# DLRM tower: all selected and gathered rows go through HBM, and the product's PSUM buffers are regrouped

**Profiler page.** How to read it: one execution, slowest core, us unless ns; L and a number is a source line. 1 busy time by engine, 2 the same in 40 slices (tenths; PEclk the granted TensorE clock), 3 DMA queues, 4 the chain that set the end, 5 groups by cost and what they waited for, 6 DMA issues and landing times.

```text
span 567.8 us, 8591 instructions
## 1 busy us (share of the span) xinstructions
PE 476.2 (84%) x3208; PEld 236.7 (42%) x3208; DVE 344.5 (61%) x576; ACT 219.2 (39%) x313; POOL 318.2 (56%) x280
## 2 busy tenths in 40 slices
PE   3997953778698899999999998999999990079996
PEld 1453521445355555555555432544444440024343
DVE  5684714335555758676778069787878872026782
ACT  2222201101211232122211187787877871036773
POOL 6788778778778878787788777777300000000000
PEclk9999985998799899999999999999999997558999
DMA  7669849999699665555552467786753222022000
GB/s 238 130 139 190 136 81 137 128 117 70 182 111 145 162 143 138 149 137 148 141 136 69 96 150 148 167 166 144 161 120 91 60 68 52 31 39 33 4 1 0
DMA packets 66641, 64.68 MB, mean 114 GB/s; under 512 B 12594, under 2 KB 54792, under 8 KB 64966
## 3 DMA queue, kind: packets, MB, share of 16 engines
q1 hardware_dynamic: 57464, 54.02, 46.1%
q0 software_dynamic: 8704, 8.93, 9.8%
q10 hardware_dynamic: 432, 1.19, 0.7%
HBM read 43.31 MB, written 14.57 MB: 102 GB/s over the span
## 4 chain that ended last, share of the span: by engine, by line
PE 59%; SPq 14%; DMA 10%; issue 8%; ACT 4%; DVE 4%; DVEq 0%; ACTq 0%
PE work L599 27%; PE work L633 19%; DMA table<-tbl 8%; SPq L265 5%; PE hid L652 5%; SPq L247 4%; ACT onehot L417 3%; PE hid L646 3%; PE turn L613 2%; DVE onehot L516 2%; SPq L231 1%; SPq L249 1%; DMA flat_parts<-h 1%; PE work L581 1%; PE hid L660 1%
## 5 line engine op out<-in xcount | busy, mean ns | idle before, releaser
L378 POOL DMA_INDIRECT emb<-tbl,idx x272 | 317.5, 1167 | 85.7 <-issue 82.6
L599 PE MATMUL work<-onehot,parts 125*64 125x512 bf16 x2256 | 259.5, 391 | 38.7 <-DVE onehot L501 30.2
L516 DVE TENSOR_TENSOR onehot<-onehot 128x1024 f32<-128x1024 f32 x120 | 147.0, 1225 | 89.4 <-ACT onehot L417 80.8
L599 PEld LDWEIGHTS work<-onehot,parts 125*64 125x64 bf16 x2256 | 137.0, 113 | 154.0 <-ACT stage L402 39.6
L633 PE MATMUL work<-moved,w_sb 39*128 39x512 f32 x512 | 134.4, 643 | 37.7 <-issue 31.3
L501 DVE TENSOR_SCALAR onehot<-ids_all,row_of 125x1024 bf16<-125x1024 f16 x384 | 156.8, 479 | 1.7 <-PE work L599 1.6
L417 ACT ACTIVATE onehot<-work 128x1024 f32<-128x1024 f32 x128 | 125.3, 1022 | 65.9 <-PE work L633 62.1
L402 ACT COPY stage<-work 128x512 f32<-128x512 f32 x44 | 25.7, 584 | 172.7 <-PE work L599 170.0
L633 PEld LDWEIGHTS work<-moved,w_sb 39*128 39x128 f32 x512 | 44.8, 192 | 100.0 <-issue 66.1
L484 DVE TENSOR_TENSOR table<-table,parts 125x512 f32<-125x512 f32 (+1 forms) x22 | 16.3, 739 | 107.4 <-ACT parts L391 107.4
L391 ACT CAST parts<-table 125x512 bf16<-125x512 f32 (+1 forms) x22 | 14.4, 656 | 78.2 <-DMA table<-tbl 78.2
(11 more groups left out here) (24 smaller groups left out, 51.8 us busy)
## 6 DMA issues: line engine op xcount, KB each, us to landing
ids_all<-ids_fp SPq DMA_DIRECT2D x21, 512.0 KB, 5.4
moved<-rows_dram SPq DMA_DIRECT2D x32, 256.0 KB
rows_dram<-stage SPq DMA_DIRECT2D x22, 256.0 KB
rows_dram<-turned_sb SPq DMA_DIRECT2D x20, 256.0 KB, 3.3
emb<-tbl,idx POOLq DMA_INDIRECT x272, 4.3
moved<-turned_sb SPq DMA_DIRECT2D x102, 32.0 KB, 8.5
table<-tbl SPq DMA_DIRECT2D x14, 224.0 KB
moved<-stage SPq DMA_DIRECT2D x88, 32.0 KB
```

Of the source, the lines that this page charges most:

```text
L378: nc.gpsimd.indirect_dma_start(emb[:, q % EMB_IN, f, h, :], None, tables[f][:], bass.IndirectOffsetOnAxis(ap=idx[:, 2 * q + h, f:f + 1], a ...
L516: nc.vector.tensor_tensor(whole, first, squares[:, n % SQ_IN, :], ALU.add).then_inc(added, 1)
L599: last = nc.tensor.matmul(work[E * h:E * (h + 1), u % 4, :], parts[:, k % TABLES_IN, part, c * E:(c + 1) * E], onehot[0:ROWS, n % RING, h ...
```

**Timings so far.**

| what | before |
|---|---|
| median of 3 runs | 572.03 us |
| profiled execution, its own time | 569.56 us |
| its span | 567.8 us |
| PE busy | 476.2 us (84%) |
| DVE busy | 344.5 us (61%) |
| POOL busy | 318.2 us (56%) |
| ACT busy | 219.2 us (39%) |
| chain that ended last, PE's share | 59% |
| same chain, SyncE's queue | 14% |
| same chain, DMA | 10% |

**Task.**

```python
e = jnp.stack([tbl_0[ids[:, 0]], ..., tbl_38[ids[:, 38]]], axis=1)     # 2048 x 39 x 64, f32
delta = jnp.einsum('uf,bfe->bue', inner_w, e)                          # inner_w: 128 x 39
z = jnp.sum(delta * delta, axis=-1)                                    # 2048 x 128
h = jnp.concatenate([z, dense_ctx], axis=1)                            # 2048 x 144
h = jnp.maximum(h @ W_top1 + b_top1, 0.0)                              # 2048 x 512
h = jnp.maximum(h @ W_top2 + b_top2, 0.0)                              # 2048 x 256
y = h @ W_top3                                                         # 2048 x 1
```

**Modification.** Three things are changed. All picked and turned values are stored to `rows_dram` and read from there: pairs 0 and 1 in blocks of fields between the units, the gathered fields of pairs 6 and 7 (`LATE`) in pieces of 16, 8 or fewer fields and the one that is left over. The product has three PSUM buffers of two banks; ACT squares in place in PSUM (chunk 0 straight into the heap), DVE adds from PSUM, and a buffer is free when its add is done. One bank holds the MLP and one the turns; the last pair's MLP uses banks of the product as well. Besides, the turns stand at other places in the schedule, the 16 stacking transfers are spread over eight tables, and two first loads and a cast are moved.

```diff
@@ -20,15 +20,17 @@
 
 TURN = 4
 TURN_BEHIND_UNIT = {3: (0, 0), 5: (0, 1), 7: (0, 2), 9: (0, 3), 10: (0, 4),
-                    12: (1, 0), 14: (1, 1), 17: (1, 2), 19: (1, 3), 20: (1, 4),
-                    22: (2, 0), 24: (2, 1), 26: (2, 2), 28: (2, 3), 29: (2, 4),
-                    31: (3, 0), 33: (3, 1), 34: (3, 2), 36: (3, 3), 37: (3, 4),
-                    39: (4, 0), 41: (4, 1), 42: (4, 2)}
-TURN_IN_SLOT = {(0, 1): (4, 3), (0, 2): (4, 4), (0, 5): (5, 0),
-                (1, 1): (5, 1), (1, 5): (5, 2), (2, 0): (5, 3), (2, 1): (5, 4), (2, 5): (6, 0),
-                (3, 1): (6, 1), (3, 4): (6, 2), (4, 0): (6, 3), (4, 1): (6, 4), (4, 4): (7, 0),
-                (5, 0): (7, 1), (5, 4): (7, 2), (5, 7): (7, 3), (6, 0): (7, 4)}
-STRAIGHT = (0, 1, 7)
+                    12: (1, 0), 14: (1, 1), 16: (1, 2), 18: (1, 3), 19: (1, 4),
+                    21: (2, 0), 23: (2, 1), 25: (2, 2), 27: (2, 3), 28: (2, 4),
+                    30: (3, 0), 31: (3, 1), 33: (3, 2), 35: (3, 3), 36: (3, 4),
+                    37: (4, 0), 38: (4, 1), 40: (4, 2), 42: (4, 3), 43: (4, 4)}
+TURN_IN_SLOT = {(0, 0): (5, 0), (0, 4): (5, 1), (1, 0): (5, 2), (1, 4): (5, 3), (1, 5): (5, 4),
+                (2, 1): (6, 0), (2, 5): (6, 1), (3, 1): (6, 2), (3, 5): (6, 3), (3, 6): (6, 4),
+                (4, 2): (7, 0), (4, 6): (7, 1), (5, 2): (7, 2), (5, 6): (7, 3), (5, 7): (7, 4)}
+FIELDS_READ = ((0, 8, 8), (8, 16, 16), (16, 21, 21))
+GATHERED_READ = {7: 0, 12: 1}
+LATE = (6, 7)
+LATE_IN_SLOT = {(5, 0): (6, (0, 1, 2, 3, 4)), (6, 0): (7, (0, 1)), (6, 1): (7, (2, 3, 4))}
 LAYER1_IN = (2, 3)
 LAYER2_IN = (5, 6)
 LAYER3_IN = 7
...
@@ -140,14 +141,11 @@
         flat_split = h1[:].rearrange("p m b -> p (m b)").bitcast(BF16)[
             :, 2 * (DC + WC):(2 + PARTS) * (DC + WC)].rearrange("p (n x) -> p n x", n=PARTS)
 
-        work = ctx.enter_context(nc.psum_tensor("work", [P, 4, BANK], F32))
-        turn = ctx.enter_context(nc.psum_tensor("turn", [P, 2, BANK], F32))
-        hid = ctx.enter_context(nc.psum_tensor("hid", [P, 2 * BANK], F32))
-        hid2 = hid[:, 0:BANK]
-        yps = hid[:, BANK:2 * BANK]
-
-        squares = onehot_all.bitcast(F32)[:, 0:SQ_IN * CCOLS].rearrange("p (s x) -> p s x", s=SQ_IN)
-        heap = onehot_all.bitcast(F32)[:, SQ_IN * CCOLS:(SQ_IN + 1) * CCOLS].rearrange(
+        work = ctx.enter_context(nc.psum_tensor("work", [P, 2 * IN_WORK, BANK], F32))
+        turn = ctx.enter_context(nc.psum_tensor("turn", [P, BANK], F32))
+        hid = ctx.enter_context(nc.psum_tensor("hid", [P, BANK], F32))
+
+        heap = onehot_all.bitcast(F32)[:, 0:CCOLS].rearrange(
             "p (h e b) -> p h e b", h=2, e=CHUNK_E)
 
         idx_ready = sem("idx_ready")
...
@@ -204,20 +203,30 @@
         def fields_of(g):
             return range(g * TURN, min((g + 1) * TURN, NG))
 
-        def out_dmas(i):
-            return 2 * len(fields_of(i % TURNS)) if i // TURNS in STRAIGHT else 1
-
         def turns_out(i):
-            return 16 * sum(out_dmas(j) for j in range(i % TURNED_IN, i + 1, TURNED_IN))
-
-        def unit_dmas(u):
-            return 5 if u % 2 == 0 else 1
+            return 16 * (i // TURNED_IN + 1)
 
         def units_out(u):
-            return 16 * sum(unit_dmas(v) for v in range(u % STAGES, u + 1, STAGES))
-
-        def freed(n):
-            return n // CHUNKS * ADDS + max(n % CHUNKS, 1)
+            return 16 * (u // STAGES + 1)
+
+        def summed(n):
+            return n // CHUNKS * ADDS + n % CHUNKS
+
+        def delta_of(n):
+            first = 2 * (n % IN_WORK)
+            return work[:, first:first + 2, :].rearrange("u k x -> u (k x)")
+
+        def hid1_of(q, m):
+            bank = work[:, 0, :] if q == PAIRS - 1 and m >= M1 // 2 else hid[:]
+            return bank[:, m % 2 * PB:(m % 2 + 1) * PB]
+
+        def hid2_of(q, m):
+            bank = work[:, 1, :] if q == PAIRS - 1 else hid[:]
+            return bank[:, m * PB:(m + 1) * PB]
+
+        def y_of(q):
+            bank = work[:, 2, :] if q == PAIRS - 1 else hid[:]
+            return bank[0:1, 0:PB]
 
         block = ctx.enter_context(nc.Block())
...
@@ -240,61 +249,62 @@
             def keep_unit(u):
                 sp.wait_ge(unit_moved, u + 1)
                 k, g = divmod(u, 2)
-                s = u % STAGES
-                if g == 0:
-                    for h in range(2):
-                        for q in range(2):
-                            sp.dma_start(moved[UP * h + k:UP * h + k + 1, q, :, :],
-                                         stage[E * h:E * (h + 1), s, q * P:(q + 1) * P]).then_inc(unit_kept[s], 16)
-                    sp.dma_start(rows_dram[2:QH, k, :, :].rearrange("q p b -> p q b"),
-                                 stage[:, s, 2 * P:].rearrange("p (q b) -> p q b", b=P)).then_inc(unit_kept[s], 16)
-                else:
-                    sp.dma_start(rows_dram[QH:PAIRS, k, :, :].rearrange("q p b -> p q b"),
-                                 stage[:, s, :].rearrange("p (q b) -> p q b", b=P)).then_inc(unit_kept[s], 16)
+                sp.dma_start(rows_dram[QH * g:QH * (g + 1), k, :, :].rearrange("q p b -> p q b"),
+                             stage[:, u % STAGES, :].rearrange("p (q b) -> p q b", q=QH)
+                             ).then_inc(unit_kept[u % STAGES], 16)
 
             def keep_turn(q, g):
                 i = q * TURNS + g
                 sp.wait_ge(turn_copied, i + 1)
                 n = len(fields_of(g))
                 first = S + g * TURN
-                slot = i % TURNED_IN
-                if q in STRAIGHT:
-                    for h in range(2):
-                        for j in range(n):
-                            row = UP * h + first + j
-                            sp.dma_start(moved[row:row + 1, q % 2, :, :], turned_sb[E * h:E * (h + 1), slot, j, :]
-                                         ).then_inc(turn_out[slot], 16)
-                else:
-                    sp.dma_start(rows_dram[q, first:first + n, :, :].rearrange("f p b -> p f b"),
-                                 turned_sb[:, slot, 0:n, :]).then_inc(turn_out[slot], 16)
-
-            def all_turned(q):
-                for g in range(TURNS):
+                sp.dma_start(rows_dram[q, first:first + n, :, :].rearrange("f p b -> p f b"),
+                             turned_sb[:, i % TURNED_IN, 0:n, :]).then_inc(turn_out[i % TURNED_IN], 16)
+
+            def wait_turned(q, gs):
+                for g in gs:
                     i = q * TURNS + g
                     sp.wait_ge(turn_out[i % TURNED_IN], turns_out(i))
 
+            def wait_units(k, g):
+                for u in (2 * k + g, 2 * k + g - 2):
+                    if u >= 0:
+                        sp.wait_ge(unit_kept[u % STAGES], units_out(u))
+
+            def read_rows(q, f0, f1, done):
+                for h in range(2):
+                    sp.dma_start(moved[UP * h + f0:UP * h + f1, q % 2, :, :], rows_dram[q, f0:f1, E * h:E * (h + 1), :]
+                                 ).then_inc(done, 16)
+
+            def read_selected(f0, f1):
+                wait_units(f1 - 1, 0)
+                for q in range(2):
+                    read_rows(q, f0, f1, early_loaded[q])
+
+            def read_gathered(q, gs, done):
+                wait_turned(q, gs)
+                f0 = S + gs[0] * TURN
+                whole = [g for g in gs if len(fields_of(g)) == TURN]
+                f1 = f0 + TURN * len(whole)
+                if whole:
+                    read_rows(q, f0, f1, done)
+                if len(whole) < len(gs):
+                    read_rows(q, f1, F, done)
+
             def load_quarter(q, r):
-                g = q // QH
                 if r == 0:
-                    for u in range(2 * S - 2 + g, 2 * S - 5 + g, -2):
-                        sp.wait_ge(unit_kept[u % STAGES], units_out(u))
-                    if q < LATE:
-                        all_turned(q)
+                    wait_units(S - 1, q // QH)
+                    if q not in LATE:
+                        wait_turned(q, range(TURNS))
                 sp.wait_ge(delta_ready, (q - 2) * CHUNKS + (r + 1) * CQ)
                 es = slice(r * E // QUARTERS, (r + 1) * E // QUARTERS)
-                top, cut = (F, 32) if q < LATE else (S, 16)
+                top, cut = (S, 16) if q in LATE else (F, 32)
                 for h in range(2):
                     for f0, f1 in ((0, cut), (cut, top)):
                         sp.dma_start(moved[UP * h + f0:UP * h + f1, q % 2, es, :],
                                      rows_dram[q, f0:f1, E * h + es.start:E * h + es.stop, :]
                                      ).then_inc(loaded[q % 2][r], 16)
 
-            def load_late():
-                all_turned(LATE)
-                for h in range(2):
-                    sp.dma_start(moved[UP * h + S:UP * h + F, LATE % 2, :, :], rows_dram[LATE, S:F, E * h:E * (h + 1), :]
-                                 ).then_inc(late_loaded, 16)
-
             def store_y(q):
```

(138 more changed lines are left out.)

**Estimate beforehand.** Bounds: transfers and SyncE's issuing queue until about 190 us, TensorE after 327 us apart from one hole. From 570 us, minus 20 (first stage), 31 (hole) and 5 (clock), plus 17 (pairs), gives 531 us; range 510 to 550.

**Effect.** Change in run time: +3.6%.

The changed kernel takes 590.19 us, median of four runs (588.79 to 594.25); the kernel before took 570.5 us in the runs beside it. The ratio is 1.0358, with a 95% interval of 1.0281 to 1.0435: slower by 3.6%. The profiled execution took 588.8 us, its span (first to last instruction) is 587.0 us.

The account below looks back on a forecast made before the run.

Parts of the forecast that it names:

- the price of the gap: At each pair's start TensorE stalls as the first square waits for the previous fold: +2.5 us, +17 us for seven pairs.
- the hole of 31.3 us: Before pair 6's product: two 17-row transfers become 16 rows and one, issued a pair earlier, saving 31 us.
- that low clock: Behind the hole before pair 6: the granted clock of 0.61 goes with the hole, an estimated -5 us.
- The first stage: Between 40 and 200 us: one-partition transfers go, few large reads replace them; about half of 38 us TensorE idle returns, -20 us.
- The slower side: Badly spread 8-row pieces for pair 7, hole stays, first stage gains nothing, pairs take 27 us: about 590 us; chance 0.04.

**Why the prediction was wrong.**

I forecast 531 us (510 to 550), faster; the kernel became slower, 590.2 against 570.5 us.

**Main cause: a gap at each pair's start, and the fall of TensorE's clock behind it.** The batch is worked off in eight pairs of 256 rows (0 to 7), and in the changed kernel the first square of each pair is written into the one buffer (the heap) in which DVE adds up the squares. So it waits for DVE's last sum, the fold, of the pair before; TensorE has then filled its three product buffers and stands still, for 1.17 and 1.13 us at the start of pair 4. Behind five of the six gaps, at the starts of pairs 2 to 7, the granted clock was at 0.50, that is 1.2 of 2.4 GHz, for 7 to 24 us. The seven pairs behind pair 0 took 30.6 us on average, where a pair without the hole told below took 24.1 to 24.4 us before: together 45 us more. (The first of the seven had no gap; it began at the low clock that pair 0 had left.) With two heaps in turn, and nothing else changed, the gap shrank to 0.61 us (0.81 us once), the clock stayed at 1.00 from pair 2 on, a pair took 24.3 to 25.2 us, and the kernel took 557.1 us instead of 590.2. With the product's old buffers put back and all values still going through HBM it took 550.1 us. So the change was two changes: all but the buffers (the way through HBM, with the turns, stacking transfers and first loads that were moved along with it) gains about 4% (a ratio of 0.9585 to the kernel before, 0.948 to 0.9691), and the new buffers on top of it cost 36 us of span (587.0 against 551.1 us).

**The step that failed most: the price of the gap.** I saw that the first square must wait for the fold, and let this stall of TensorE cost +2.5 us a pair, +17 us for seven; it came to about 6.5 us a pair. As a gap the price was right: the one pair that ran at a clock of 1.00 took 26.7 us, 2.6 us more than before, and with the gap filled by matmuls whose result nothing uses all pairs from 2 on took 26.3 to 27.2 us, at a clock of 1.00. What I left out is that its cost doesn't end when work comes back. At the start of pair 4 eight product matmuls took 3.78 us behind the gap, against 1.92 us at the full clock. The clock's part was worth 21 us of span (587.0 to 565.9 us with the gap filled). The row for it stood in the profile before: behind the hole of 31.3 us the granted clock was 0.61 for 20 us. I took an estimated 5 us for that low clock off together with the hole, and didn't ask where else the change would let TensorE stand.

The Trainium skill describes a case like this in "TensorE: Matmul & The Clock Gate" (Part 1, the section on a second failure mode): a kernel that cycles through PSUM banks lets TensorE idle for moments between groups of matmuls, often enough that its clock swings between the two levels. The trace agrees: 0.67 to 0.89 in the mean over six of the seven pairs, 0.50 behind five of the six gaps, 1.00 from pair 2 on where they were filled.

**The first stage: -20 us forecast, +0.7 us measured.** Between 40 and 200 us I expected TensorE to get back about half of its 38 idle us, as the many transfers to single partitions go away; the first product started 0.7 us later instead. The transfers were lightened as I said (DMA share 0.71 instead of 0.88 between 40 and 200 us), and TensorE ran without a stop from 16 to 94 us. But the new reads from HBM, which I had called few and let cost nothing, stand in the one queue ahead of the table loads, and TensorE waited four times for tables, 30.7 us in all. The picks still ended some 10 us earlier than before, and a wait of 11.7 us for the last of the reads took that back. SyncE's issues and the chain in the kernel after, around the first two of the four waits:

```profile
91.34 1.52 SPq L276 DMA_DIRECT2D moved<-rows_dram  x4
...
94.27 7.34 SPq L240 DMA_DIRECT2D table<-tbl  x2
...
107.24 1.30 SPq L276 DMA_DIRECT2D moved<-rows_dram  x4
...
111.24 11.24 SPq L240 DMA_DIRECT2D table<-tbl  x2
```

```profile
95.82 13.29 DMA table<-tbl
...
117.62 15.05 DMA table<-tbl
```

Behind a group of reads, the two transfers of a table load took 7.34 and 11.24 us to be issued, and the ones that the chain waited for took 13.29 and 15.05 us, partly in the same time. With the reads moved behind the last table load (one run, 573.8 us), the four waits were gone and the picks ended at 279 us instead of 316, so the reads were the cause; TensorE then waited 31 us for them before pair 0, and most of the gain went there.

**Pair 0, which I had not counted.** In the changed kernel the last reads held TensorE up for 11.7 us before the first product, and pair 0 ran at 0.50 throughout, 33.4 us instead of 23.8. In all five kernels with a wait of 11 us or more at that place pair 0 took 33.4 or 33.5 us at 0.50; in the kernel before, with 0.7 us there, it ran at 1.00. The changed kernel without the wait was not run.

**The hole of 31.3 us: right.** Before, TensorE stood for 31.3 us ahead of pair 6, for which two transfers of 17 rows each had to land; I forecast that the hole goes when they are cut into 16 rows and one and issued a pair earlier. It is gone, and the low clock behind it (6.5 us, I had 5) with it. In the trace of the kernel before the 34 rows, of 32 KB each, move one after another from 447.7 to 500.4 us, each from where the one before it ended; over most of the hole the DMA engines carried 30 GB/s at a share of 0.10, some small transfers for pair 7 included. The Trainium skill, "DMA: Bandwidth & Descriptors" (the section on why a DMA increments its semaphore by 16), says that a transfer is split over the largest number of engines up to 16 that divides the outer size of both its sides, which for 17 is one engine. The trace agrees, and the rows that moved one at a time show more: the two transfers did not run side by side either.

**The slower side that I named was the wrong one.** Its strongest way was a hole that stays because the reads for pair 7 are badly spread, a first stage that gains nothing and pairs of 27 us, which came to about 590 us. That the measured time is 590.2 us is luck: no such hole came. The first stage did gain nothing, but the loss came from the pairs, 45 us instead of 20, and from pair 0.

In sum: the forecast of 531 us, +20 for the first stage, +28 for seven pairs at 30.6 instead of 26.6 us, +10 for pair 0, comes to 589 us.

**What to carry to other kernels.**

A gap on TensorE costs more than its length when the granted clock falls behind it: price a new wait of a TensorE that was busy throughout at the gap and at half speed for a stretch behind it (here 7 to 24 us), and look in the profile before for a place where that has already happened. When buffers are merged to save PSUM, look at the hand-over between two rounds of the loop: here the accumulator that both rounds shared was the tight place, and a second one of 4 KB a partition gave back 33 us. A transfer that is put ahead of others in a queue is not free because there are few of its kind: what stands behind it in the queue, and who waits for that, is its price.

**What I had not expected of the hardware.**

The clock did not come back through product work alone. The whole of pair 0 (33.4 us) TensorE was busy without a stop and the granted clock stayed at 0.50; busy time of the kernel after from there on:

```profile
361.00:370.00 9.00, 9.00 (x24) 3.78 (x23) 5.25 (x5) 5.91 (x7) 6.83 (x8) 0.50 0.54 129
370.00:372.00 2.00, 2.00 (x7) 1.00 (x7) 1.35 (x2) 0.83 (x2) 1.66 (x2) 0.62 0.54 113
372.00:390.00 18.00, 18.00 (x81) 8.18 (x77) 12.24 (x11) 12.97 (x19) 13.47 (x15) 1.00 0.67 138
```

The clock rose at 371.5 us, at the end of the first two MLP steps (128 rows of weights, where the product has 39 in each half). With the old product buffers, and with two heaps, it stayed at 0.50 through these two steps and rose with the next two, at 379 us. In pair 3 of the changed kernel it stayed at 0.50 through all four steps of the first layer, and rose only with the second layer's, between 441 and 444 us. In the kernel before the same product of pair 0 ran at 1.00 behind picks that had not stopped: in these runs it kept a high clock, but alone it did not bring a low one back. Why was not tested.
